# Preparation and layer 0's node stage merged, one gathered edge table, other group sizes

### What is the reference?

```python
edge_index = jnp.stack([src, dst])
h = jnp.maximum(_layernorm(x, axis=-1), 0.0)
x = x + _L0_gnn_ref(h, L0_gnn_weight, L0_gnn_bias, src, dst, edge_weight)
# _L0_gnn_ref(x, weight, bias, rows=src, cols=dst, vals=edge_weight):
support = jnp.matmul(x, weight)
msgs = vals[:, None] * support[cols]
out = jax.ops.segment_sum(msgs, rows, num_segments=x.shape[0]) + bias
# layers 1 to 3 follow: relations with gates, and two attention layers
```

### What was edited?

`prepare` and `nodes(…, 0)` become one block, `setup`: x comes in seven chunks, statistics are taken by chunk, and the conversions, flags and turns of the edge fields stand between the tiles of the node pipeline, on fixed tiles. The five fields go through SBUF into one DRAM table, `edge_blk`, whose rows of 5 x 128 words are gathered with 7 indirect DMAs. The groups are 10, 18, 26, 26 and 24 batches (before: 20, 22, 22, 21, 19). A table is zeroed only as far as its group needs: 16 pieces of table 0 in `setup`, 24 of table 1 during group 0, 16 and 8 more during groups 1 and 2; the first 40 pieces write 8 rows in a row per partition. The seven copies of `flag_rows` move to group 3.

```diff
-GROUPS = (20, 22, 22, 21, 19)
+GROUPS = (10, 18, 26, 26, 24)
-FILL_PIECES = (2 * max(GROUPS) + (NT - 1) // 4) // 2
-FILL_EARLY = 18
+FILLS = tuple(n + (NT - 1) // 8 for n in GROUPS)
+FILL_FIRST = FILLS[0]
...
+def setup(nc, t, ins):
...
+    CONVERT, FLAGS, SPLIT = 13, 25, 43
+    turns = {17 + u: divmod(u, 2) for u in range(10)}
+    turns.update({45: (5, 0), 46: (5, 1)})
...
+            def _(act):
+                for k, a in enumerate(src_in):
...
+                    nc.scalar.dma_start(raw[0:FULL, k, :], a[0:FULL * BP * P].rearrange("(p j) -> p j", p=FULL)).then_inc(loaded[k], 16)
...
+                for k in range(5):
+                    act.wait_ge(loaded[k], 32)
+                    nc.scalar.dma_start(blk[:, :, k, :],
+                                        raw[0:NBP, k, :].rearrange("p (j e) -> p j e", e=P)).then_inc(s["blk_out"], 16)
...
+            def _(dve):
...
+                for i in range(NT):
+                    freed(dve, prod[i % 2], i // 2)
+                    dve.wait_ge(turned[i % 2], i // 2 + 1)
+                    nc.vector.tensor_copy(hT[:, i % 2, :, :].rearrange("p c n -> p (c n)"), pT[i % 2][:, 0:F]).then_inc(copied[i % 2], 1)
+                    if i + BN < NT:
+                        bn(i + BN)
...
+                    if i == CONVERT:
+                        dve.wait_ge(s["rows_in"], SC * 16)
+                        nc.vector.tensor_copy(dstf[:, :, :], got[:, :, 0, :]).then_inc(s["by_step"], 1)
...
+                    if i - 1 in turns:
+                        take_edges(*turns[i - 1])
+                    if i == FLAGS:
+                        dve.wait_ge(s["shifted"], 32)
...
+                    if i == SPLIT:
+                        dve.wait_ge(s["flags"], 16)
+                        dve.wait_ge(s["tails"], 16)
...
+            def _(pool):
...
+                pool.wait_ge(s["blk_out"], 5 * 16)
+                for c in range(SC):
+                    nc.gpsimd.indirect_dma_start(got[:, c, :, :].rearrange("p k e -> p (k e)"), None, t["edge_blk"][:, :],
+                                                 bass.IndirectOffsetOnAxis(ap=block_of[:, c:c + 1], axis=0)).then_inc(s["rows_in"], 16)
+                pool.wait_ge(s["rows_in"], SC * 16)
...
+                for i in range(NT):
+                    if i % 3 == 0 and i // 3 < FILL_FIRST:
+                        fill_rows(nc.gpsimd, t, 0, i // 3, zeros[:, :, :], t["filled"][0])
+                    pool.wait_ge(normed[i % 2], i // 2 + 1)
+                    last = nc.gpsimd.tensor_tensor(t["x"][:, i, :], t["x"][:, i, :], bias[:, :], ALU.add)
+                last.then_inc(s["biased"], 1)
+                pool.wait_ge(s["biased"], 1)
+                pool.wait_ge(t["filled"][0], 16 * FILL_FIRST)
...
-        eng.dma_start(rows.rearrange("(q p) f -> p q f", p=P), t["zero"][:, :].unsqueeze(1).to_broadcast([P, 8, RW])).then_inc(done, 16)
+    eng.dma_start(rows.rearrange("(p q) f -> p q f", p=P), zeros).then_inc(done, 16)
...
 def sorted_edges(nc, t, ins):
...
+                    if q == 0:
+                        sp.wait_ge(t["filled"][1], 16 * FILLS[1])
...
-                    if b < len(FILL_LATE):
-                        fill(sp, t, 1, FILL_LATE[b], t["filled"][1])
+                    if b < first_batch(1):
+                        if b == 0:
+                            sp.wait_ge(s["cleared"], 1)
+                        for k in range(b * FILLS[1] // first_batch(1), (b + 1) * FILLS[1] // first_batch(1)):
+                            fill_rows(sp, t, 1, k, back[:, 0:2, :, :].rearrange("p a q f -> p (a q) f"), t["filled"][1])
+                    elif b < first_batch(1) + FILLS[2] - FILLS[0]:
+                        fill_rows(sp, t, 0, b - first_batch(1) + FILLS[0], one_zero, t["filled"][2])
+                    elif first_batch(2) <= b < first_batch(2) + FILLS[3] - FILLS[1]:
+                        fill_rows(sp, t, 1, b - first_batch(2) + FILLS[1], one_zero, t["filled"][3])
+                    elif first_batch(3) <= b < first_batch(3) + H - 1:
...
+                        sp.dma_start(rep[:, b - first_batch(3) + 1, :, :], rep[:, 0, :, :]).then_inc(s["repeated"], 16)
...
-                        if g < 2:
-                            pool.wait_ge(t["filled"][g], 16 * FILL_PIECES)
-                        else:
+                        if g == 1:
+                            pool.wait_ge(t["filled"][1], 16 * FILLS[1])
...
-            prepare(nc, t, ins)
-            nodes(nc, t, ins, 0)
+            setup(nc, t, ins)
             sorted_edges(nc, t, ins)
```

More of the change, by code:

```diff
@@ L124, in sb, with bank, both @@
         def sb(name, shape, dt=F32):
[L125 to L133, removed]
+            return ctx.enter_context(nc.sbuf_tensor("s_" + name, shape, dt))
+        def bank(n):
+            return ctx.enter_context(nc.psum_tensor("s_" + n, [P, 512], F32))
+        sem = ctx.enter_context(semaphores(nc, "s_"))
+        def both(n):
+            return [sem(n + "0"), sem(n + "1")]
+        raw = sb("raw", [P, 5, BP * P], I32)
+        lastf = sb("lastf", [NBP, BP])
+        limit, tile_no = sb("limit", [P, NT - 1]), sb("tile_no", [P, NT - 1])
         below = sb("below", [P, NT - 1, BP])
-        count = sb("count", [P, NT - 1])
-        leave = sb("leave", [P, NT - 1])
+        count, leave = sb("count", [P, NT - 1]), sb("leave", [P, NT - 1])
         step_no = sb("step_no", [P, SC])
@@ L141, in prepare @@
         tile_i = sb("tile_i", [SC, P], I32)
[L142 to L147, removed]
+        got = sb("got", [P, SC, 5, P], I32)
+        rows = {k: sb(f"rows{k}", [P, SC, P]) for k in (LOC, SRC, IDX1)}
+        rows[TAIL] = raw[:, 3, :].bitcast(F32).rearrange("p (c e) -> p c e", e=P)
@@ L148, in prepare @@
+        dstf, loc_b = sb("dstf", [P, SC, P]), sb("loc_b", [P, SC, P], BF16)
+        here, before = raw[:, 0, :].bitcast(F32), raw[:, 1, :].bitcast(F32)
+        flags = raw[:, 2, :].bitcast(F32).rearrange("p (c e) -> p c e", e=P)
         split, split_c = sb("split", [P, 2, SC]), sb("split_c", [SC, 2, P])
         edge_pad = sb("edge_pad", [1, 2])
-        ps = [ctx.enter_context(nc.psum_tensor(f"prep_ps{i}", [P, 1024], F32)) for i in range(2)]
-        pc = ctx.enter_context(nc.psum_tensor("prep_pc", [P, 512], F32))
@@ L152, in prepare @@
[L152 to L155, removed]
+        zeros = sb("zeros", [P, 8, RW])
+        w, bias, eps = sb("w", [P, 2, F]), sb("bias", [P, F]), sb("eps", [P, 1])
@@ new lines, in setup @@
+        stats = sb("stats", [P, NT, 6])
+        mean, diff, var, std = (sb(n, [P, 2, TC]) for n in ("mean", "diff", "var", "std"))
+        rstd, shift = sb("rstd", [P, NT]), sb("shift", [P, NT])
+        h, hT = sb("h", [P, 2, F]), sb("hT", [P, 2, 2, P])
+        ps = [bank(f"ps{i}") for i in range(2)]
+        pc = bank("pc")
+        pT, pm = [bank(f"pT{i}") for i in range(2)], [bank(f"pm{i}") for i in range(2)]
+        names = ["padded", "blk_out", "consts", "zeroed", "counted", "chain", "counts_in", "steps_ready", "rows_in", "by_step", "localized", "halved",
+                 "by_step_out", "shifted", "flag_set", "flags_out", "tails", "flags", "rep", "split_min", "split_p", "split_t", "split_out",
+                 "tile_t", "tile_c", "tile_out", "tile_in", "tail_ready", "x_last", "w_in", "bias_in", "eps_set", "stat_done", "var_ready",
+                 "std_ready", "scale_ready", "zeros_set", "biased"]
@@ L156, in prepare @@
         s = {n: sem(n) for n in names}
-        scr = [t["dst_blk"], t["src_blk"], t["type_blk"], t["w0_blk"], t["w1_blk"]]
+        loaded = [sem(f"loaded{k}") for k in range(5)]
+        x_in = [sem(f"x_in{c}") for c in range(TC)]
+        normed, turned, copied, prod, taken = (both(n) for n in ("normed", "turned", "copied", "prod", "taken"))
+        edges_turned, edges_taken = both("edges_turned"), both("edges_taken")
         src_in = [ins["dst"], ins["src"], ins["edge_type_16"], ins["edge_weight"], flat(ins["edge_weight1"])]
+        blk = t["edge_blk"].rearrange("(p j) (k e) -> p j k e", j=BP, e=P)
@@ L159, in prepare, with field @@
+        def field(k):
+            return rows[k] if k in rows else got[:, :, 3 if k == W0 else 4, :].bitcast(F32)
         with nc.Block() as block:
@@ L161, in _ @@
             def _(sp):
[L163 to L173, removed]
-                xin = ins["x"]
-                sp.dma_start(t["x"][:, 0:NT - 1, :], xin[0:(NT - 1) * P, :].rearrange("(t p) f -> p t f", p=P)).then_inc(s["x_in"], 16)
-                sp.dma_start(t["x"][0:LAST, NT - 1, :], xin[(NT - 1) * P:N, :]).then_inc(s["x_in"], 16)
+                xin = ins["x"]
+                for c in range(TC):
+                    full = min(TC, NT - 1 - c * TC)
+                    lo = c * TC
+                    sp.dma_start(t["x"][:, lo:lo + full, :], xin[lo * P:(lo + full) * P, :].rearrange("(t p) f -> p t f", p=P)).then_inc(x_in[c], 16)
+                    if c == 0:
```

(170 more changed lines are left out.)

145 lines of the change are left out of this document (70 added, 75 removed).

### What does the profiler show before the change?

One profiled execution on the slowest core, in us unless ns is written; L12 is line 12 of the kernel. 1 busy time (PEld: TensorE's weight loads), 2 busy tenths in 40 slices (PEclk: granted clock), 3 DMA queues, 4 the chain that ended last, 5 costly groups with the idle time before them and its releaser, 6 DMA issues. The chain is left out here.

```text
span 5922.5 us, 78091 instructions
## 1 busy us (share of the span) xinstructions
PE 4370.1 (74%) x14421; PEld 2705.8 (46%) x14421; DVE 4002.2 (68%) x13205; ACT 2500.4 (42%) x7545; POOL 3350.2 (57%) x3541
## 2 busy tenths in 40 slices
PE   0567888888799998888788664666666557777774
PEld 0335666666444443333333243444444345555553
DVE  0534666676622223666666687888888879999998
ACT  0334676777622221000000044555555466767663
POOL 2277676676000001777777527777777367777772
PEclk9788999999999998666655577777788777777876
DMA  8666777778644444333333313444444345555553
GB/s 258 214 197 190 227 241 225 236 247 256 173 142 151 146 142 138 106 106 105 105 105 105 89 43 108 113 112 112 112 113 112 92 144 162 160 163 161 158 162 111
DMA packets 561542, 894.49 MB, mean 151 GB/s; under 512 B 74871, under 2 KB 426125, under 8 KB 561032
## 3 DMA queue, kind: packets, MB, share of 16 engines
q0 software_dynamic: 160864, 447.24, 25.3%
q1 hardware_dynamic: 371128, 412.98, 23.0%
q10 hardware_dynamic: 29120, 29.82, 1.6%
HBM read 595.34 MB, written 300.29 MB: 151 GB/s over the span
## 5 line engine op out<-in xcount | busy, mean ns | idle before, releaser
L1291 POOL DMA_INDIRECT a_rows<-head_table,a_index x1664 | 1591.6, 956 | 527.8 <-issue 386.5
L1127 POOL DMA_INDIRECT e_rows<-msg_table,e_index x832 | 788.6, 948 | 1129.1 <-DVE e_index L1138 895.9
L1615 PE MATMUL a_psum<-a_rows,a_S 128*128 128x272 f32 (+1 forms) x3328 | 1208.6, 523 | 69.8 <-DVE agg L1510 68.7
L1091 POOL DMA_INDIRECT sorted<-e_sent,e_index x832 | 807.6, 971 | 387.8 <-issue 197.9
L1190 PE MATMUL e_psum<-e_rows,e_S 128*128 128x256 f32 x1664 | 867.4, 636 | 189.2 <-DMA e_rows<-msg_table,e_index 110.6
L1615 PEld LDWEIGHTS a_psum<-a_rows,a_S 128*128 128x128 f32 x3328 | 815.4, 262 | 287.8 <-DVE agg L1510 119.0
L1510 DVE TENSOR_TENSOR agg<-agg,a_psum 128x128 f32 (+2 forms) x3328 | 811.8, 284 | 81.7 <-PE a_psum L1615 63.7
L1190 PEld LDWEIGHTS e_psum<-e_rows,e_S 128*128 128x128 f32 x1664 | 385.9, 284 | 670.9 <-DMA e_rows<-msg_table,e_index 285.4
L627 PE MATMUL n_pm<-agg,n_hT 128*128 128x512 f32 x1568 | 686.4, 596 | 0.0
L922 DVE TENSOR_TENSOR x<-x,e_pred 128x256 f32 x1072 | 450.5, 420 | 298.3 <-PE e_pred L1041 141.4
L1041 PE MATMUL e_pred<-e_back,e_S 128*128 128x256 f32 x2144 | 565.0, 401 | 59.3 <-DVE x L922 45.5
(11 more groups left out here) (272 smaller groups left out, 5738.3 us busy)
## 6 DMA issues: line engine op xcount, KB each, us to landing
e_back<-sorted SPq DMA_DIRECT2D x268, 520.0 KB, 4.8
msg_table<-n_msg SPq DMA_DIRECT2D x49, 2048.0 KB, 7.5
a_loc_row<-loc_step SPq DMA_DIRECT2D x104, 512.0 KB
sorted<-zero ACTq DMA_DIRECT2D x28, 1040.0 KB
sorted<-zero SPq DMA_DIRECT2D x28, 1040.0 KB
e_loc_row<-loc_half SPq DMA_DIRECT2D x104, 256.0 KB
a_rows<-head_table,a_index POOLq DMA_INDIRECT x1664
sorted<-e_sent,e_index POOLq DMA_INDIRECT x832
```

The costliest lines, as they stand in the source:

```text
L1091: nc.gpsimd.indirect_dma_start(table(g)[:, :], bass.IndirectOffsetOnAxis(ap=index[:, b % 4, k:k + 1], axis=0), sent[:, b % 2, k, :], None) ...
L1127: nc.gpsimd.indirect_dma_start(rows[:, u, g, :], None, t["msg_table"][:, :], bass.IndirectOffsetOnAxis(ap=index[:, u, g:g + 1], axis=0)).t ...
L1291: nc.gpsimd.indirect_dma_start(rows[:, u, g, 0:F + H], None, t["head_table"][:, :], bass.IndirectOffsetOnAxis(ap=index[:, u, g:g + 1], axi ...
L1615: nc.tensor.matmul(p_sum[g % 4][:, 0:WL], S[:, u, g, :], rows[:, u, g, 0:WL], start=True, stop=True).then_inc(s["sum_done"], 1)
```

### What were the times without the change?

| | before |
|---|---|
| time, median of 3 runs | 5922.31 us (5918.51 to 5928.38) |
| profiled execution, its own time | 5924.24 us |
| its span | 5922.5 us |
| PE busy | 4370.1 us (74%) |
| DVE busy | 4002.2 us (68%) |
| POOL busy | 3350.2 us (57%) |
| ACT busy | 2500.4 us (42%) |
| DMA | 894.49 MB, mean 151 GB/s |

### Faster or slower?

The edit saved 2.3% of the run time.

| | before | after |
|---|---|---|
| time, median of 4 runs | 5923.02 us (5918.51 to 5928.38) | 5786.17 us (5780.17 to 5795.03) |
| ratio, 95% interval | | 0.9771 (0.9755 to 0.9786) |
| span of the profiled execution | 5922.5 us | 5787.6 us |
| sorted stage starts | 260.8 us | 144.4 us (116.4 sooner) |
| from there to the first scatter | 32.6 us | 27.8 us (4.8 less) |

The kernel is faster by 137 us, at 5786 us where 5777 us was forecast. The last five rows are differences of starts in the two timelines (the 2.1 us from the last add to the next stage are the same in both); together they make the 134.9 us between the spans.

What follows compares the result with a forecast made beforehand. No engine limits the first 293 us; a chain of transfers and waits sets the preparation's end. Sum: 5922 - 150 (sorted stage starts sooner) + 5 (sorted stage longer) = 5777 us, range 5730 to 5825 us.

Steps and rivals of the forecast that it cites:

- the merged stage: Preparation and node stage run together: the node pipeline fills the waits, so the sorted stage starts near 110 us, 150 us sooner.
- the sorted stage: Stage behind preparation and nodes: savings before and in the scatters, against a longer tail and fills, make it about 5 us longer.
- the gathered rows arrive near 43 us: In the merged stage: the edge-field rows, fetched with seven gathers, were estimated to arrive near 43 us.
- From the arrival of the rows to the end: In the merged stage: the last 36 of 49 tiles, with conversions and turning of the edges, take another 60 to 70 us.
- Seven gathers instead of 35: In the merged stage: seven gathers of whole rows replace 35; no separate time was given.
- All of this lies on the path, because nothing else ran in that time: Preparation and node stage: the whole 150 us by which the sorted stage starts sooner was claimed to shorten the kernel.
- Less to count ahead of the first scatter in the smaller first group: Start of the sorted stage: the smaller first group saves about ten counts before the first scatter, some 6 us.
- The scatters: Sorted stage: 10 instead of 20 batches without reductions, the next 44 with 1.8 quads each instead of 2.5; about 20 us less.
- Ten more quads behind the last scatter: End of the sorted stage: the last group leaves 60 quads instead of 50 to add, costing about 25 us.
- The fills beside group 0: Sorted stage, first ten batches: 24 fills, 25 MB in some 100 us on top of the scatters, cost 5 to 10 us.
- The strongest way to the other side: Transfers hold the merged stage until about 220 us, fills hold group 1 50 us more: near 5935 us; chance of slower 0.03.

### Why was the prediction right?

The time fell in the range, 9 us above the point. That it fell so near is luck: the merged stage gained 34 us less than forecast, and the sorted stage, forecast 5 us longer, came out 25 us shorter. The two errors, of some 30 us each, cancelled.

- **The merged stage, forecast 150 us shorter, came out 116 us shorter.** This is the main cause of the result: the sorted stage starts at 144.4 us instead of 260.8 us. The mechanism was right, the node pipeline runs in the waits of the preparation. The term that was mis-sized is "the gathered rows arrive near 43 us": they had landed only by 72.4 us. The loads of the edge fields, 111 partitions each, were slow. ScalarE, which issued them and then the stores to the joint table, could do nothing else until 50.9 us, so no tile could be normalized and VectorE, waiting for the first square root, had the block numbers only at 56.3 us; the joint table stood in DRAM at 59.9 us, when the gathers began. With each load cut into 96 and 15 partitions and nothing else changed, ScalarE was free at 25 us, the rows were there by 49 us, and the kernel was 29 us faster still (ratio 0.9722 to the kernel before, 0.9771 for the change). With the loads issued by GpSimd instead, the rows were there by 41 us, the sorted stage started at 109 us, as forecast, and the kernel was 36 us faster (0.9710).
- **From the arrival of the rows to the end, forecast 60 to 70 us:** 72.0 us, and 67.7 us where the rows came when the forecast had them. This term was about right.
- **Seven gathers instead of 35 were counted as a saving.** As built they weren't one: with five tables and 35 gathers put back the rows landed 4 us sooner, by 68.1 us, and the ratio was 0.9749, with an interval that overlaps that of the change.
- **"All of this lies on the path, because nothing else ran in that time"** holds, but it hid two causes in one. In the kernel before, the zero fills alone, moved out of the preparation with the stages still in series, were worth some 44 us (ratio 0.9926). The fills had stretched a chain of dependent transfers by 38 us and held the barrier behind it for another 9 us; that is a gain without any merging. The remaining 70 us or so, by subtraction, are the merging.
- **Less to count ahead of the first scatter in the smaller first group, forecast 6 us:** 4.8 us.
- **The scatters, forecast 20 us less, took 45.7 us less.** The direction was right and the size wrong. The forecast allowed for little gain in groups 1 and 2, the 44 batches behind the first group, where a batch carries 1.8 quads (a quad is four blocks read back for reduction) and not 2.5; those batches took 10.6 us, close to the 10.1 us of a batch without reductions, where the kernel before needed 11.4 us on average. With the old groups put back into the changed kernel the batches were at 11.5 us again. So the group sizes make the difference, but why is open: fewer quads a batch cannot be all of it, since the last group, with 2.7 to 2.8 quads a batch, took only 10.4 us a batch before and after.
- **Ten more quads behind the last scatter, forecast 25 us:** 25.9 us.
- **The fills beside group 0, allowed 5 to 10 us:** nothing. Its ten batches took 10.1 us each (10.3 us before) with the DMA moving 364 GB/s.
- **What the sum left without a price:** the smaller first group also needs ten pieces fewer to be zeroed ahead of the barrier. With the old groups the merged stage ended 23 us later, in part on transfers that still ran when GpSimd had nothing left to do (13 us idle, 4 us in the change), and the kernel lost 51 us of the gain (ratio 0.9857). The forecast had the groups at no net gain (6 and 20 us less, 25 us more).
- The stages behind the sorted one took 6 us more in the profiled execution. No run bears on it, and the four timed runs differ by 15 us; it stays open.
- The strongest way to the other side had the transfers of the fills, of x and of the flags hold the merged stage until 220 us. Transfers did hold it, but those of the edge fields, and for 34 us beyond the forecast of 110 us.

### What carries over to other kernels?

An engine that issues DMAs ahead of its own first instruction is a stage of the chain: price its issues and its waits like compute, and put them on an engine that has nothing to do (here that was worth 36 us, together with faster loads). Before merging two stages to fill waits, look at what makes the waits: bulk transfers that nothing needs yet (here zero fills) may be worth moving by themselves. In the forecast here the order of one engine's program was missing: the block numbers, the first tile and the stores all stood behind slow loads. And when a sum lands well, check its terms one by one; this one was right to 9 us with two errors of about 30 us.

### What did the runs show of the hardware?

A load of 111 partitions of 3.5 KB, issued by ScalarE at 2.82 us, was first used at 17.30 us; cut into 96 and 15 partitions the same field was there at 10.88 us, and the DMA engines' busy share between 15 and 25 us rose from 0.39 to 1.09. Zero fills whose pieces write 8 rows in a row per partition ran beside the scatters at 364 GB/s, where the kernel before moved 318 to 338 GB/s from 64 to 194 us with its DMA engines full; the mix of transfers differs, and no run isolated it.

Small two-input operations of VectorE took long beside GpSimd's adds. The timelines of VectorE and of GpSimd in the kernel after:

```profile
73.20 2.23 DVE L293 TENSOR_TENSOR s_diff<-s_stats 128x7 f32<-128x7 f32 x1
75.47 2.78 DVE L294 TENSOR_TENSOR s_mean<-s_stats 128x7 f32<-128x7 f32 x1
...
79.07 0.63 DVE L296 SCALAR_TENSOR_TENSOR s_diff<-s_diff 128x7 f32<-128x7 f32 x1
```

```profile
73.06 2.08 POOL L458 TENSOR_TENSOR x<-x,s_bias 128x256 f32<-128x256 f32 x3
75.08 0.56 POOL L759 DMA_DIRECT2D sorted<-s_zeros  x1
75.66 2.08 POOL L458 TENSOR_TENSOR x<-x,s_bias 128x256 f32<-128x256 f32 x3
```

The 128x7 operations take 2.23 and 2.78 us here and 0.17 us at 8.74 us, when GpSimd was idle; they end 0.3 and 0.5 us after GpSimd's rows of three adds. It is not small: ScalarE waited 8.0 us, until 80.41 us, for the values that come of them, and the node pipeline stood. The Trainium skill (SBUF — State Buffer, "SBUF: two separate sides") says that VectorE and GpSimd share a pair of ports, which an operation of VectorE with two inputs in SBUF and one of GpSimd that reads SBUF hold in turn; the trace agrees, but no run isolated it.
